# RWKV block on Trainium2: mixing and decay in half-height row tiles, and the bonus added by VectorE

### Which function is being tuned?

```python
xa = _ln(x, ln1_w, ln1_b)
sx = concatenate([state[:, 1:2] - xa[:, :1], xa[:, :-1] - xa[:, 1:]], axis=1)
xxx = tanh((xa + sx * maa_x) @ maa_w1).reshape(b, l, 5, 32)
xxx = einsum('blfd,fde->blfe', xxx, maa_w2)                     # 5 x (32 -> 512)
xm = xa[:, :, None] + sx[:, :, None] * (maa_stack + xxx)
xk, xw, xv, xr, xg = (xm[:, :, j] for j in range(5))
w = exp(-exp(time_decay + tanh(xw @ td_w1) @ td_w2))            # 512 -> 64 -> 512
r, k, v, g = xr @ Wr.T, xk @ Wk.T, xv @ Wv.T, silu(xg @ Wg.T)
# for each token: a = k v^T; out = r (u * a + s); s = a + w * s
# out normalised per head, gn_w, gn_b
x1 = x + og * g @ Wo.T
xc = _ln(x1, ln2_w, ln2_b)                                      # token shift gives xk2, xr2
out = x1 + sigmoid(xr2 @ Wfr.T) * (square(relu(xk2 @ Wfk.T)) @ Wfv.T)
```

### Which lines change?

Mixing: the low-rank activations are laid out as five blocks of columns and twice on the partitions (rows 0 to 31 and 64 to 95), each with a block of 32 rows of ones under it. Each half of 64 rows computes half of the output channels; the matmuls alternate between the halves. The tanh that fills the tile becomes ten instructions of 32 partitions. The low-rank product has 128 and 32 columns of weights in place of 96 and 96. Decay: the first product is computed twice (128 output rows in place of 64), the second is split into two halves of 64 rows. Bonus: the two identity matmuls are gone, and VectorE adds the bonus to ps_w in place once the sums are complete. The orders of the work of all engines are written anew; the part for TensorE's slot is shown.

```diff
-                for m in range(2):
+                for m, ranks in ((0, P), (1, DM)):
                     for c in range(CH):
-                        mm = nc.tensor.matmul(ps_m[0:ROWS, 0, m * N:(m + 1) * N], w1[:, c, m * ROWS:(m + 1) * ROWS], cols(xx, c),
+                        mm = nc.tensor.matmul(ps_m[0:ranks, 0, m * N:(m + 1) * N], w1[:, c, m * P:m * P + ranks], cols(xx, c),
                                               start=(c == 0), stop=(c == CH - 1))
...
-                for m in range(CH):
-                    mm = nc.tensor.matmul(chunk(ps_m, m), w2[:, j, m * P:(m + 1) * P],
-                                          lor[:, (j // 3) * N:(j // 3 + 1) * N], start=True, stop=True)
+                for m in range(2):
+                    for g in range(2):
+                        rows = slice(g * ROWT, (g + 1) * ROWT)
+                        mm = nc.tensor.matmul(chunk(ps_m, 2 * g + m), w2[rows, j, m * P:(m + 1) * P],
+                                              lor[rows, j * N:(j + 1) * N], start=True, stop=True)
                 mm.then_inc(mix_done, 1)
...
-                    mm = nc.tensor.matmul(ps_x[0:DD, 0, 0:N], td1[:, c, :], cols(xm[0], c), start=(c == 0), stop=(c == CH - 1))
+                    mm = nc.tensor.matmul(ps_x[:, 0, 0:N], td1[:, c, :], cols(xm[0], c), start=(c == 0), stop=(c == CH - 1))
                 mm.then_inc(td_done, 1)
                 for h in range(2):
                     hold_x(h, exp_done, nth(2, s, h + 1))
-                    for m in range(2 * h, 2 * h + 2):
-                        mm = nc.tensor.matmul(chunk(ps_x, m), td2[0:DD, m * P:(m + 1) * P], tdt, start=True, stop=True)
-                    mm.then_inc(w_done, 1)
+                for m in range(2):
+                    for h in range(2):
+                        rows = slice(h * DD, (h + 1) * DD)
+                        mm = nc.tensor.matmul(chunk(ps_x, 2 * h + m), td2[rows, m * P:(m + 1) * P], tdt[rows, :], start=True, stop=True)
+                        if m:
+                            mm.then_inc(w_done, 1)
...
-            def bonus_mm(s):
-                pe.wait_ge(bonus_ready, nth(1, s, 1))
-                for b in range(2):
-                    mm = nc.tensor.matmul(ps_w[:, b, 0:2 * N], ident, bonus[:, b * HW:(b + 1) * HW],
-                                          start=False, stop=False, skip_group_check=True)
-                mm.then_inc(bonus_summed, 1)
...
+            def bonus_add(s):
+
+                dve.wait_ge(summed, nth(BATCHES, s, BATCHES))
+                dve.wait_ge(bonus_ready, nth(1, s, 1))
+                tt(halves(ps_w), halves(ps_w), pair(bonus), ALU.add).then_inc(bonus_summed, 1)
+
             def w_mean(s):
 
-                dve.wait_ge(summed, nth(BATCHES, s, BATCHES))
                 dve.wait_ge(bonus_summed, nth(1, s, 1))
...
             def lora_tanh(s):
                 act.wait_ge(lora_done, nth(1, s, 1))
-                act_on(lor[0:ROWS, :], ps_m[0:ROWS, 0, 0:2 * N], ACT.Tanh).then_inc(lora_act, 1)
+                for j in ORDER:
+                    row = j * DM % P
+                    for g in range(2):
+                        ins = act_on(lor[g * ROWT:g * ROWT + DM, j * N:(j + 1) * N],
+                                     ps_m[row:row + DM, 0, (j // 4) * N:(j // 4 + 1) * N], ACT.Tanh)
+                ins.then_inc(lora_act, 1)
...
             def slot(s):
 
+                do(lora_mm, s + 1)
+                do(sum_mm, s - 1, 4)
                 do(c_turn_mm, s - 2)
-                do(bonus_mm, s - 1)
+                do(mix_mm, s + 1, 0)
                 do(sum_mm, s - 1, 5)
                 do(mix_mm, s + 1, 1)
                 do(sum_mm, s - 1, 6)
+                do(mix_mm, s + 1, 2)
                 do(decay_mm, s + 1)
                 do(sum_mm, s - 1, 7)
-                do(mix_mm, s + 1, 2)
+                do(mix_mm, s + 1, 3)
+                do(key_mm, s + 1)
                 do(fk_mm, s - 2)
-                do(key_mm, s + 1)
+                do(value_mm, s + 1)
                 do(sum_mm, s, 0)
-                do(mix_mm, s + 1, 3)
-                do(value_mm, s + 1)
+                do(fr_mm, s - 2)
                 do(sum_mm, s, 1)
                 do(mix_mm, s + 1, 4)
                 do(fv_mm, s - 2)
-                do(fr_mm, s - 2)
                 do(receptance_mm, s + 1)
                 do(sum_mm, s, 2)
+                do(a_turn_mm, s + 2)
                 do(bonus_key_mm, s)
-                do(a_turn_mm, s + 2)
-                do(sum_mm, s, 3)
                 do(wo_mm, s - 1)
                 do(gate_mm, s + 1)
-                do(lora_mm, s + 2)
-                do(sum_mm, s, 4)
-                do(mix_mm, s + 2, 0)
+                do(sum_mm, s, 3)
```

More of the change, by code:

```diff
@@ L42 @@
 DM, DD, MIX = 32, 64, 5
-ROWS = 3 * DM
+ROWT = 2 * DM
 ORDER = (1, 0, 2, 3, 4)
@@ L131, in rwkv_kernel @@
         usel = u_flat[:, :].rearrange("p (q n m) -> p q n m", q=CH, n=BTH)
[L132 to L135, removed]
+        LW1, LW2 = 0, CH * MIX * DM
+        LTD1 = LW2 + MIX * E // 2
+        LTD2 = LTD1 + CH * P
+        lora = sb("lora", P, LTD2 + E // 2)
         w1 = lora[:, LW1:LW2].rearrange("p (c n) -> p c n", c=CH)
@@ L425, in opening @@
                 do(load_x, 0)
-                do(load_wa, 0, 1)
-                do(load_con, 0)
-                do(load_pa, 0)
-                do(load_att, 0)
-                do(load_wc, 0, 1)
[L431 to L435, removed]
+                do(load_att, 0)
+                do(load_pa, 0)
+                do(load_pg, 0)
+                do(load_con, 0)
+                do(load_s0, 0)
@@ L436, in opening @@
+                do(load_wa, 0, 1)
+                do(load_wc, 0, 3)
+                do(load_lora, 0)
+                do(load_x, 1)
+                do(load_wa, 0, 3)
+                do(load_att, 1)
+                do(load_wa, 0, 2)
+                do(load_wc, 0, 1)
                 do(load_wa, 0, 0)
-                do(load_wc, 0, 3)
-                do(load_att, 1)
-                do(load_s0, 0)
                 do(load_v, 0, 0)
-                do(load_wc, 0, 2)
+                do(load_x, 2)
@@ L442, in opening @@
                 do(load_v, 0, 1)
-                do(load_x, 2)
                 do(load_v, 0, 2)
                 do(load_v, 0, 3)
+                do(load_wc, 0, 2)
+                do(load_pc, 0)
                 do(load_v, 0, 4)
                 do(load_v, 0, 5)
+                do(load_v, 0, 6)
+                do(load_v, 0, 7)
+                do(load_v_bh, 0)
+                do(load_u, 0)
                 do(load_wc, 0, 0)
-                do(load_u, 0)
-                do(load_pg, 0)
+                do(load_att, 2)
@@ L480, in slot @@
-                do(weights, s - 1, 10)
+                do(weights, s - 2, 12)
+                do(load_v, s - 1, 8)
+                do(store_o, s - 2)
+                do(load_v, s - 1, 9)
+                do(weights, s - 1, 3)
+                do(load_v, s - 1, 10)
+                do(load_o, s - 2)
+                do(weights, s - 2, 8)
+                do(load_v, s - 1, 11)
+                do(load_ffn, s - 2)
+                do(load_v, s - 1, 12)
+                do(store_x, s - 3)
+                do(load_residual, s - 2)
@@ L481, in slot @@
+                do(load_v, s - 1, 13)
+                do(load_v, s - 1, 14)
+                do(weights, s - 1, 5)
+                do(load_v, s - 1, 15)
+                do(weights, s - 1, 6)
                 do(load_v, s, 0)
                 do(load_v, s, 1)
-                do(weights, s - 1, 12)
                 do(load_v, s, 2)
-                do(weights, s - 1, 8)
+                do(load_x, s + 2)
                 do(load_v, s, 3)
@@ L488, in slot @@
                 do(load_v, s, 5)
-            def closing():
[L492 to L497, removed]
+                do(load_v_bh, s)
+                do(load_att, s + 2)
+                do(load_v, s, 6)
+                do(weights, s - 1, 10)
+                do(load_gate, s - 1)
+                do(weights, s - 1, 14)
+                do(weights, s - 1, 7)
+                do(load_v, s, 7)
+                do(weights, s - 1, 9)
+                do(load_s0, s + 1)
+            def closing():
+                do(weights, 12, 12)
+                do(weights, 13, 9)
+                do(weights, 14, 3)
                 do(load_v, 13, 8)
+                do(load_ffn, 12)
                 do(store_o, 12)
-                do(load_ffn, 12)
+                do(weights, 14, 12)
                 do(load_o, 12)
-                do(weights, 12, 9)
-                do(load_att, 15)
                 do(load_v, 13, 9)
                 do(load_v, 13, 10)
+                do(weights, 13, 10)
+                do(weights, 13, 3)
                 do(load_v, 13, 11)
@@ L522, in closing @@
                 do(load_v, 14, 7)
-                do(weights, 14, 9)
[L524 to L542, removed]
+                do(load_ffn, 13)
```

(192 more changed lines are left out.)

169 lines of the change are left out of this document (60 added, 109 removed).

### What does the profiler show before the change?

One profiled execution on the slowest core, in us unless ns is written; L12 is line 12 of the kernel. 1 busy time (PEld: TensorE's weight loads), 2 busy tenths in 40 slices (PEclk: granted clock), 3 DMA queues, 4 the chain that ended last, 5 costly groups with the idle time before them and its releaser, 6 DMA issues.

```text
span 1356.2 us, 20444 instructions
## 1 busy us (share of the span) xinstructions
PE 1251.4 (92%) x7360; PEld 921.9 (68%) x7360; DVE 1150.5 (85%) x1187; ACT 674.4 (50%) x1362; POOL 847.9 (63%) x644
## 2 busy tenths in 40 slices
PE   4999899999999999999999999999999999987766
PEld 3887677686767678676776867677686766764424
DVE  2499998998989899998989989898998999999710
ACT  3434354644555464455546446554644646453543
POOL 1488587585848757684874858487485847666401
PEclk9999999999999999999999999999999999998888
DMA  7475655555646555874656647455654636656210
GB/s 281 135 219 159 175 158 158 163 155 136 177 122 161 154 163 164 248 228 137 170 152 191 190 127 231 140 161 155 161 155 126 175 106 167 178 140 174 82 54 14
DMA packets 256660, 215.06 MB, mean 159 GB/s; under 512 B 107184, under 2 KB 240432, under 8 KB 254256
## 3 DMA queue, kind: packets, MB, share of 16 engines
q1 hardware_dynamic: 204336, 191.75, 49.6%
q10 hardware_dynamic: 52224, 22.02, 5.9%
HBM read 176.99 MB, written 36.70 MB: 158 GB/s over the span
## 4 chain that ended last, share of the span: by engine, by line
PE 51%; DVE 30%; ACT 9%; issue 6%; DMA 2%; POOL 1%; SPq 1%; ACTq 0%; DVEq 0%
PE ps_x L760 18%; PE ps_x L769 16%; DVE ring L1088 14%; PE ps_m L809 7%; DVE ring L1097 6%; PE ps_w L857 3%; ACT xn_c L1394 2%; DVE x L1150 2%; ACT L1394 2%; PE ps_x L823 2%; PE ps_x L818 2%; DVE xm L1079 2%; PE ps_w L877 1%; DVE ovar L1130 1%; DVE sx L1064 1%
## 5 line engine op out<-in xcount | busy, mean ns | idle before, releaser
L608 POOL TENSOR_TENSOR ring<-key,v_rep 128x888 f32<-128x888 f32 x256 | 533.3, 2083 | 72.5 <-DMA v_rep<-v_chan 72.0
L1088 DVE TENSOR_TENSOR_SCAN ring<-ps_d,ring 128x448 f32<-128x448 f32 x512 | 527.4, 1070 | 0.0
L1097 DVE TENSOR_TENSOR ring<-ring,ps_r 128x896 f32<-128x896 f32 x256 | 275.3, 1075 | 34.0 <-ACT ps_r L1394 31.6
L615 POOL TENSOR_TENSOR xm<-xm,xa 128x896 f32<-128x896 f32 x80 | 164.3, 2054 | 128.4 <-DVE xm L1079 128.4
L809 PE MATMUL ps_m<-lor,lora 128*128 128x224 f32 x640 | 142.1, 365 | 27.5 <-ACT lor L1394 21.5
L809 PEld LDWEIGHTS ps_m<-lor,lora 128*128 128x128 f32 x640 | 114.9, 189 | 57.4 <-ACT lor L1394 28.2
L629 POOL TENSOR_TENSOR xm<-xm,xa 128x896 f32<-128x896 f32 x16 | 30.8, 1927 | 196.4 <-ACT xm L1394 196.4
L857 PE MATMUL ps_w<-ring,con 128*32 128x224 f32 x2048 | 123.3, 361 | 3.3 <-DVE o_bh L1123 2.0
L1394 ACT ACT_TABLE_LOAD x80 | 102.6, 1283 | 40.1 <-PE ps_x L769 24.5
L769 PE MATMUL ps_x<-w_o,o_ch 128*112 128x512 f32 x256 | 115.7, 605 | 7.2 <-DVE o_ch L1145 7.2
L760 PE MATMUL ps_x<-xk,w_fk 128*128 128x224 f32 x512 | 105.6, 367 | 9.5 <-POOL xk L620 9.5
(11 more groups left out here) (81 smaller groups left out, 1701.0 us busy)
## 6 DMA issues: line engine op xcount, KB each, us to landing
v_rep<-v_chan SPq DMA_DIRECT2D x1024, 112.0 KB, 2.7
v_chan<-v_x ACTq DMA_DIRECT2D x16, 448.0 KB, 3.2
v_head<-v_x ACTq DMA_DIRECT2D x32, 224.0 KB, 5.0
g_mid<-gate ACTq DMA_DIRECT2D x16, 448.0 KB, 3.3
v_bh<-v_head SPq DMA_DIRECT2D x16, 448.0 KB, 4.8
gate<-g_mid SPq DMA_DIRECT2D x16, 448.0 KB, 3.9
o_head<-o_bh SPq DMA_DIRECT2D x16, 448.0 KB, 2.7
o_ch<-o_head SPq DMA_DIRECT2D x16, 448.0 KB, 4.0
```

What stands on the lines that cost most here:

```text
L608: nc.gpsimd.tensor_tensor(tile_of(i)[:, :, :, 1:T], key_b, v_rep[:, n % VRING].rearrange("p q (j t) -> p j q t", t=T)[:, :, :, 0:T - 1], A ...
L615: nc.gpsimd.tensor_tensor(by_seq(xm[n % 2][:, :]), by_seq(xm[n % 2][:, :]), now(xa), ALU.add).then_inc(xm_ready, 1)
L1088: ins = nc.vector.tensor_tensor_scan(state, decay, state, 0.0, ALU.mult, ALU.add)
L1097: tt(tile, tile, rec_b.unsqueeze(1).broadcast_to([P, PAIR, CH * T]), ALU.mult).then_inc(read_done, 1)
```

### How fast was the old version?

| | |
|---|---|
| time, median of 3 runs | 1354.4 us (1354.01 to 1356.4) |
| the profiled execution, its time | 1358.01 us |
| the profiled execution, its span | 1356.2 us |
| TensorE matmuls (PE), busy | 1251.4 us (92%), 7360 instructions |
| TensorE weight loads (PEld), busy | 921.9 us (68%), 7360 instructions |
| VectorE, busy | 1150.5 us (85%), 1187 instructions |
| ScalarE, busy | 674.4 us (50%), 1362 instructions |
| GpSimd, busy | 847.9 us (63%), 644 instructions |
| granted TensorE clock, mean | 0.981 |
| chain that ended last | PE 51%, DVE 30%, ACT 9%, issue 6% |

### What did the forecast say?

TensorE was taken to set the pace, VectorE close behind. Saving 3.3 us a step, less about 1.3 for tanh and 0.4 for equally full engines, gave 1.6 us, some 24 us over 15 steps: 1331 us, between 1302 and 1356.

### Faster or slower?

Run time stayed within half a per cent, up by 0.28%.

The changed kernel takes 1360.8 us in the median of 20 runs (1353.6 to 1365.4), the kernel before 1356.2 us in 20 runs beside it: a ratio of 1.0028, 95% interval 1.0016 to 1.0040. It is slower by 0.3%. The profiled execution took 1357.5 us, near the fast end of these runs, and its span (1355.6 us) is as long as that of before, so the trace shows where gains and losses cancel rather than the last 5 us.

A forecast was written before the change was run, and what follows sets the result against it.

The forecast's parts named there:

- The halves of 64 rows run in pairs: Mixing matmuls, 222 ns each, 4.5 us a step: as two 64-row halves they may overlap, saving 2.0 us a step.
- 3.3 us of TensorE work a step are removed: TensorE: mixing 2.0 us, the decay's four second matmuls 0.4, the identity pair 0.85; 52 us in all.
- The wait for the tanhs: Between low-rank product and first mixing matmul: ten tanhs, 4 us in a row, lengthen TensorE's 1.6 us wait by 1 to 2.
- The sum: Per step: 3.3 us minus about 1.3 for tanh and some 0.4 for two equally full engines, 1.6 us gained.
- VectorE comes to 74.6 us a step: One added 128x896 addition, 1.07 us a step, brings VectorE to 74.6 us beside TensorE's 74.9.
- With the wait hidden: If TensorE's wait between low-rank product and mixing were hidden, the time would be near 1310 us.
- The rival named in the forecast: Halves do not overlap: 0.85 us a step won against 2 to 3 lost, about 1378 us; slower overall had chance 0.12.
- the tanh term: Before the first mixing matmul: one tanh of 0.54 us becomes ten of some 0.4; about 1.3 us a step taken off.
- The price of a short ScalarE instruction: Each of the ten tanhs replacing one of 0.54 us was put at some 0.4 us.

### Why was the prediction wrong?

The forecast was 1331 us, from 1302 to 1356, with 0.84 on faster; measured were 1360.8 us, slower by 0.3%.

The main cause is the ten tanhs. The half-height layout needs the low-rank activations written as ten pieces of 32 partitions, 0.35 us each, 3.5 us in a row, where one instruction of 0.54 us did. They stand between the low-rank product and the first mixing matmul, where TensorE has little else to do. With the tiles and VectorE's addition in the unchanged order of work the kernel took 1387.9 us; the same with two tanhs in place of ten (which leaves out part of the activations) took 1328.1 us. That is 60 us for eight instructions a step, or 3.7 us for each of 16 steps, of which 8 x 0.35 = 2.8 us are the instructions themselves. The rest fits the lower clock: with ten tanhs TensorE waited 4.8 us a step and the granted clock then stood at 0.50 for 6.8 us, in nearly every step; with two it waited 1.6 us, and the clock stood at 0.50 for 3.4 us in every second step.

In the changed kernel they share the place with a second cause, the product of the bonus, which VectorE's new list makes behind scan 13 in place of scan 12 and for which TensorE waits 3.0 us in each step of the steady part. Eight tanhs fewer alone gave 7.8 us there, and the product earlier alone 11.4; both together gave 28.8 us, down to 1332.0. So with the product early the eight tanhs cost 17.4 us, and with two tanhs the late product costs 21.0. The new order is no loss in sum all the same: with all ten tanhs it took 27 us less than the old one.

Point by point:

- The halves of 64 rows run in pairs: right. A mixing matmul occupied 128 ns in place of 222. A matmul of the kernel before that had 64 rows as well, but without a partner in the other half, occupied 223 ns. The Trainium skill, TensorEngine Tiling (Array Packing), section Available Configurations, lists two tiles of 64 rows by 128 columns; the trace agrees, with 128 ns for each of a pair.
- 3.3 us of TensorE work a step are removed, 52 us in all: mis-sized. Each matmul of the program stands in the trace as two records, so a step has 640 / 16 = 40 mixing records and not 20, and four identity records and not two. Over the whole span the mixing fell from 142.1 to 89.0 us, the second decay product from 28.4 to 16.5, and 28.6 us of identity matmuls went: 94 us, or 5.9 a step. TensorE's busy time fell by only 51 us. The other groups of matmuls grew by 31 us together, most of all those behind the wait, where the clock was low: the sums went from 123.3 to 134.9 us and the transposes of the second norm from 16.6 to 25.1. The remaining 12 us are groups that overlap less with one another. That the forecast and the measured fall in busy time agree is chance.
- The wait for the tanhs, 1.6 us a step, grows by 1 to 2 us in the new order, about 1.3 us a step in the sum: this step failed, twice over. With the old order the wait grew by 3.2 us, about the full length of the added tanhs. In the new order the batch of sums that was to fill the gap waits itself, 3.0 us a step, for the product of the bonus, a path that the forecast did not have. With that product ahead of scan 12 in place of behind scan 13, the wait for the tanhs appeared, up to 2.6 us a step, and the kernel took 1349.4 us. Two tanhs in place of ten gave 1353.0 us, with the bonus wait unchanged. Both edits gave 1332.0 us, 2.4% under the changed kernel, more than 0.8% and 0.6% together.
- The sum had no term for the clock. In ten steps running a wait of 3.0 us was followed by 3.4 us at half clock, in which the same 16 matmuls took 1.72 us in place of 0.96: an estimate from these figures is 1.5 us of work lost a step. Together with the wait, 3.0 us where it was 1.6, this is more than the 1.3 us that the forecast took off for the tanhs.
- The start was left out of the sum. The first scan of step 3 came 14.2 us later than before. With tiles and addition in the old order it came 11.3 us later, and with two tanhs in that order 3.7 us earlier than before: so most of the loss is the tanhs', and some 3 us the new order's. In the changed kernel two tanhs give 7.8 us back, and with the bonus product early as well 10.9; that product early alone gives nothing. Each of these is read from one trace.
- VectorE comes to 74.6 us a step, level with TensorE: nearly, 470.6 us of 500, at 78.2 us a step, is 73.6. (The step of before was 79.3 us and not 80.6, by the spacing of its scans, so TensorE began at 76.9 and VectorE at 72.3.) It did not decide the outcome. In the old order the kernel with VectorE's addition was 8 us faster than the one with the identity matmuls. It bears on what could still be won: with two tanhs in the old order a step takes 77.0 us, and VectorE is busy for 475 of 500 us. So of the 5.9 us of TensorE work that were removed only 2.3 us came through in the step. That VectorE holds it there was not tested.
- With the wait hidden the time would be near 1310 us: not reached, with two tanhs and the bonus product early 1332.0 us, with two tanhs in the old order 1328.1.
- The rival named in the forecast, halves that don't overlap (1378 us), was not what happened. The loss came from the tanh term that it held only as a side cost. That 1332.0 us stands beside the 1331 of the forecast is chance: it takes eight tanhs away, which the forecast had counted as a loss.

The price of a short ScalarE instruction was about right (0.4 us forecast, 0.35 measured). The Trainium skill, ScalarE: Activation LUTs, section Rules for kernel authors, gives about 0.3 us for each instruction whose bias is a pointer operand, and 0.83 ns for each element. The tanhs here are given no bias. The traces show 0.347 us for 224 elements and 0.539 for 448, so (0.539 - 0.347) / 224 = 0.86 ns each, which agrees, and 0.16 us fixed, about half of that price; the measurement decides.

What a working kernel with fewer tanhs would take is open: the two-tanh kernels leave out part of the activations, and no layout that needs fewer pieces was tried.

### What carries over to other kernels?

When a layout makes one engine's work cheaper, count what the producer of that layout pays, as the length of its whole run of instructions at the place where the next engine waits, and ask how many microseconds of other work the order has there, and what that work waits for itself: in the unchanged order 3 us of added ScalarE work in such a gap cost more than 5.9 us of TensorE work removed from the step brought in, since the step shortened by only 2.3 us, from 79.3 to 77.0, once eight of the ten tanhs were gone. A wait that the profile names can hide a second one beside it; remove both before judging either. And divide a group's count by the number of steps before multiplying its time, as one matmul of the program may be two records.

### What did the runs show of the hardware?

- TensorE's clock fell from 2.4 to 1.2 GHz within a list that is 94% busy. A wait of 3.0 us was followed by 3.4 us at 0.50 (16 matmuls of the sums took 1.72 us in place of 0.96), a wait of 4.8 us by 6.8 us; the 1.6 us waits of the kernel before were followed by none from 166 to 1219 us of its span.
- The length of the wait alone does not decide it. With tiles, addition and two tanhs in the old order, waits of 1.6 us were followed by 3.4 us at 0.50 in every second step from 261 to 876 us; with two tanhs and the bonus product early, waits of 2.5 us were followed by 3.4 us at 0.50 in some steps and by none in others; and one of the 3.0 us waits of the changed kernel was followed by none.
- The steps became equal where a dip stood in each: 78.5 us, four times in a row in the changed kernel, and 81.9 us, seven times in a row with the tiles alone in the old order. With VectorE's addition in place of the identity matmuls seven steps of the same order stayed at 81.9 us and the last four fell to 79.8: so a gain of 1 us or so did not show in most of the steps. What holds the steps at these lengths was not tested.
- Two half-height matmuls (64 rows, 224 columns) in different halves occupied 128 ns each; one with 64 rows and no partner 223 ns, as much as one with 128 rows (222 ns).
